# The head of an attention and expert kernel, divided anew over four engines and four blocks

## What was changed

The statistics come in four blocks of 16 tiles. z of seven groups is made on GpSimd, of seven on ScalarE and of two on VectorE; the copies out of PSUM are divided anew between ScalarE and VectorE, and the order of TensorE's work, the banks and the waits follow fixed lists. One Sqrt of a constant stands ahead of ScalarE's first real work. The first router steps run in two halves of 32 tiles. All 64 base moves go from ScalarE, in the attention loop, to GpSimd, after its last z and ahead of its first scatter. The copies `tile_before` on VectorE are gone; seven narrow products for each of two banks take the place of one wide one. Counting and placing products move ahead of the key and query projections of the next group, `finish(1)` moves behind `tile_sums`, and one sum over experts moves into `gates`. The diff, cut to its core:

```diff
-        BLOCKS = [(0, 2 * C), (2 * C, 6 * C), (6 * C, NT)]
-        DVE_GROUPS = 10
-        TURN_ORDER = [0, 1, 2, 3, 4, 5, 10, 6, 11, 7, 12, 8, 13, 9, 14, 15]
-        turn_bank = {g: 4 + at % 3 for at, g in enumerate(TURN_ORDER)}
-        lv_bank = {g: 2 * (at % 2) for at, g in enumerate(TURN_ORDER)}
+        BLOCKS = [(t0, t0 + 2 * C) for t0 in range(0, NT, 2 * C)]
+        ACT_Z, DVE_Z, POOL_Z = (0, 1, 3, 5, 8, 11, 13), (6, 14), (2, 4, 7, 9, 10, 12, 15)
+        ACT_ZT, DVE_ZT = (0, 1, 2, 3, 4, 6, 7, 8, 9, 14, 13, 12), (5, 11, 10, 15)
+        ACT_LV, DVE_LV = (0, 1, 2, 3, 5, 7, 8, 9, 10, 13, 12, 14, 15), (4, 6, 11)
+        TURN_BANKS = ((0, 3, 6, 9, 14, 15), (1, 4, 7, 11, 13), (2, 5, 8, 10, 12))
+        LV_BANKS = ((0, 2, 4, 6, 8, 11, 13, 14), (1, 3, 5, 7, 9, 10, 12, 15))
+        turn_bank = {g: 4 + at for at, line in enumerate(TURN_BANKS) for g in line}
+        lv_bank = {g: 2 * at for at, line in enumerate(LV_BANKS) for g in line}
...
+            def normalise(g):
+                pool.wait_ge(scale_ready, g // G + 1)
+                for t in range(g * G, (g + 1) * G):
+                    last = pool.tensor_scalar(rows[:, t, Z], rows[:, t, BASE], r12[:, t:t + 1], z_off[:, t:t + 1],
+                                              ALU.mult, ALU.add)
+                last.then_inc(z_pool, 1)
+
+            normalise(2)
+            normalise(4)
+            normalise(7)
...
+            normalise(9)
+            normalise(10)
+            normalise(12)
+            normalise(15)
...
+            pool.wait_ge(scale_ready, len(BLOCKS) + 1)
+            pool.wait_ge(z_act, len(ACT_Z))
+            pool.wait_ge(z_dve, len(DVE_Z))
+            pool.wait_ge(z_pool, len(POOL_Z))
+            for n in range(NG):
+                for t in range(n * G, (n + 1) * G):
+                    last = pool.tensor_scalar(rows[:, t, BASE], rows[:, t, BASE], r1p[:, t:t + 1],
+                                              base_off[:, t:t + 1], ALU.mult, ALU.add)
+                last.then_inc(base_done, 1)
...
             root(0)
-            act.wait_ge(scale_ready, 1)
             normalise(0)
             normalise(1)
             save_zT(0)
-            normalise(2)
+            normalise(3)
+            root(1)
             save_zT(1)
-            normalise(3)
             save_zT(2)
             save_zT(3)
+            save_lv(0)
+            save_lv(1)
+            normalise(5)
             act.wait_ge(w_summed, 2)
             act.activation(w_sum[:, REST], psum[:, 7, REST], ACT.Copy).then_inc(w_sum_saved, 1)
-            root(1)
-            save_lv(0)
-            act.wait_ge(scale_ready, 2)
-            normalise(4)
-            save_lv(1)
+            save_lv(2)
             save_zT(4)
-            normalise(5)
-            save_lv(2)
-            save_zT(5)
             root(2)
-            normalise(6)
+            save_zT(6)
             save_lv(3)
-            for g in range(7, DVE_GROUPS):
-                normalise(g)
-                save_zT(g - 1)
-                save_lv(g - 3)
-            save_zT(DVE_GROUPS - 1)
-            for g in range(DVE_GROUPS - 3, DVE_GROUPS):
-                save_lv(g)
+            save_zT(7)
+            normalise(8)
+            save_lv(5)
+            normalise(11)
+            save_zT(8)
+            save_lv(7)
+            save_zT(9)
+            root(3)
+            save_lv(8)
+            normalise(13)
+            save_lv(9)
+            save_zT(14)
+            save_zT(13)
+            save_lv(10)
+            save_zT(12)
+            save_lv(13)
+            save_lv(12)
+            save_lv(14)
+            save_lv(15)
...
-            def move_base(n):
-                for t in range(n * G, (n + 1) * G):
-                    last = act.activation(rows[:, t, BASE], rows[:, t, BASE], ACT.Identity,
-                                          bias=base_off[:, t:t + 1], scale=r1p[:, t:t + 1])
-                last.then_inc(base_done, 1)
...
-                if n < EARLY:
-                    for g in range(EARLY * n + 1, EARLY * (n + 1) + 1):
-                        move_base(g)
-                elif EARLY * EARLY + 1 + n - EARLY < NG:
-                    move_base(EARLY * EARLY + 1 + n - EARLY)
...
+            def batch_stats(b):
+                dve.wait_ge(x_in[b], 16)
+                for t in range(b * C, (b + 1) * C):
                     last = dve.bn_stats(stats[:, t, :], rows[:, t, BASE])
-                stat_link(last)
+                stat_put(last)
+
+            def block_variances(k):
+                ts = slice(*BLOCKS[k])
+                dve.wait_ge(stat_step, stat_count[0])
...
-            dve.wait_ge(scale_ready, len(BLOCKS))
-            for g in range(DVE_GROUPS, NG):
...
+            def shift_half(half):
+                ts = slice(half * NT // 2, (half + 1) * NT // 2)
+                part = rA[:, ts, :]
+                over_part = [P, NT // 2, E]
+                link(dve.tensor_tensor(score[:, ts, :], lv[:, ts, 0:E],
+                                       sq[:, 1, ts].unsqueeze(2).to_broadcast(over_part), ALU.mult))
+                link(dve.tensor_tensor(part, score[:, ts, :], rbt[:].unsqueeze(1).to_broadcast(over_part), ALU.add))
+                link(dve.tensor_reduce(t64[:, ts], part, AX_X, ALU.max))
+                link(dve.tensor_tensor(part, part, t64[:, ts].unsqueeze(2).to_broadcast(over_part), ALU.subtract))
+                assert half == 0 or chain[0] == SHIFTED
+                bs = slice(half * B // 2 * E, (half + 1) * B // 2 * E)
+                link(dve.tensor_reduce(by_b_e(v64[:, bs]), by_batch(part).rearrange("p b c e -> p b e c"), AX_X, ALU.max))
+                assert half == 0 or chain[0] == TOKEN_MAX
...
-                step(dve.tensor_tensor(tile_before[:].rearrange("t a k u -> t (a k) u"),
-                                       tile_sum[:].unsqueeze(2).to_broadcast([NT, K2, NT]),
-                                       before_h[0:NT, 0:NT].unsqueeze(1).to_broadcast([NT, K2, NT]), ALU.mult))
...
+                link(dve.tensor_reduce(t64[:], rC[:], AX_X, ALU.add))
...
+            batch_stats(0)
+            batch_stats(1)
+            block_variances(0)
+            batch_stats(2)
+            block_scales(0)
+            batch_stats(3)
+            router_weights()
+            block_variances(1)
+            centre_router()
+            value_weights()
+            batch_stats(4)
+            block_scales(1)
+            batch_stats(5)
+            normalise(6)
+            block_variances(2)
+            save_zT(5)
+            block_scales(2)
+            batch_stats(6)
+            save_lv(4)
+            batch_stats(7)
+            save_lv(6)
+            block_variances(3)
+            save_zT(11)
+            block_scales(3)
+            normalise(14)
+            save_zT(10)
+            save_lv(11)
+            dve.scalar_tensor_tensor(base_off[:], m_sum[:, :, 0], -0.5, rs[:, 0, :], ALU.mult, ALU.mult)
+            dve.tensor_scalar(r1p[:], rs[:, 0, :], 1.0, None, ALU.add).then_inc(scale_ready, 1)
+            dve.wait_ge(lv_act, ACT_LV.index(7) + 1)
+            dve.wait_ge(lv_dve, DVE_LV.index(6) + 1)
+            shift_half(0)
+            save_zT(15)
+            dve.wait_ge(lv_act, len(ACT_LV))
+            dve.wait_ge(lv_dve, len(DVE_LV))
+            shift_half(1)
...
-            finish(1)
             mask(2)
             tile_sums()
+            finish(1)
...
-                    pe.matmul(place, ones_h[0:NT, :], tile_before[:, a].rearrange("p k t -> p (k t)"),
-                              start=False, stop=False)
+                    for k in range(K):
+                        pe.matmul(place[:, k * NT:(k + 1) * NT],
+                                  tile_sum[:, a * K + k:a * K + k + 1].to_broadcast([NT, P]), before_h[0:NT, 0:NT],
+                                  start=False, stop=False)
...
+                if n == 2:
+                    route_counts()
                 if ahead:
                     project(n + 1, "k")
+                if n == 2:
+                    route_totals()
...
-                if n == 2:
-                    route_counts()
                 add_state(n, 0)
                 if n == 0:
                     route_sums(1)
+                if n == 2:
+                    route_places()
                 if ahead:
                     project(n + 1, "q")
                 add_state(n, 1)
...
-                if n == 2:
-                    route_places()
```

More of the change, by code:

```diff
@@ L137, in sparse_block_kernel @@
         member = sb("member", [P, 2, K, NT], BF16)
-        tile_before = sb("tile_before", [NT, 2, K, NT], BF16)
         placed = sb("placed", [P, 2, K, NT])
@@ L191, in sparse_block_kernel @@
             "rw_loaded rw_pe rw_step w_scaled w_summed w_sum_saved w_step")
-        (stat_step, var_ready, sqrt_out, scale_ready, z_act, z_dve, zT_act, zT_dve, base_done) = steps(
-            "stat_step var_ready sqrt_out scale_ready z_act z_dve zT_act zT_dve base_done")
```

(141 more changed lines are left out.)

32 lines of the change are left out of this document (removed).

## The program it belongs to

```python
# x: (8, 1024, 128), eight experts, top two
xn = layernorm(x)
# attention branch: normalises xn again, with gain and bias
a = layer_norm(xn, ln_g, ln_b)
q, k, v = split(a @ qkv_w + qkv_b)
k = k * sigmoid(a @ gate_w + gate_b)
q, k = elu(q) + 1, elu(k) + 1
attn = (q @ k^T) * lower_triangle            # per batch, 1024 x 1024
attention = (attn @ v) / (sum(q * cumsum(k)) + 1e-6)
# expert branch
scores = (xn @ router_w^T + router_b) / max(temperature, 0.1)
gates = three sinkhorn rounds over experts and over the tokens' places (axis -1, then axis -2)
top2 gates, renormalised
experts = sum over the two of gate * ((relu(xn @ wg[e]) * (xn @ wp[e])) @ wo[e])
out = x + attention + (xn + experts)
```

## The kernel as it stood

| what | value |
|---|---|
| device time, median of 3 runs (lowest to highest) | 490.15 us (487.28 to 493.24) |
| device time of the profiled execution | 491.07 us |
| span of the profiled execution | 489.0 us |
| busy: TensorE, VectorE, ScalarE, GpSimd | 386.1, 269.6, 239.4, 211.2 us |
| mean granted TensorE clock, share of full speed | 0.935 |
| first routing operation on VectorE (score) starts | 59.30 us |
| first scatter on GpSimd starts | 113.19 us |
| last scatter ends issuing | about 228.4 us |
| first expert products on TensorE | 236.02 us |

### One profiled run, no edit

How to read it: one execution, slowest core, us unless ns; L and a number is a source line. 1 busy time by engine, 2 the same in 40 slices (tenths; PEclk the granted TensorE clock), 3 DMA queues, 4 the chain that set the end, 5 groups by cost and what they waited for, 6 DMA issues and landing times.

```text
span 489.0 us, 8797 instructions
## 1 busy us (share of the span) xinstructions
PE 386.1 (79%) x2274; PEld 301.8 (62%) x2274; DVE 269.6 (55%) x749; ACT 239.4 (49%) x626; POOL 211.2 (43%) x248
## 2 busy tenths in 40 slices
PE   0457876779289889992898899998989999898891
PEld 0357634536157566671686777787767777776771
DVE  3775689966235766563254554554444545554541
ACT  0876345638157656461344544454444544453540
POOL 3220000005714536546065555556555565546563
PEclk9988978869769999998699999999999999999997
DMA  7999994001213222323755555555533444344110
GB/s 211 314 336 337 308 315 122 20 13 66 101 53 101 75 98 78 108 100 122 216 154 154 152 155 154 156 153 154 143 101 112 115 120 114 111 116 113 49 40 4
DMA packets 61085, 66.76 MB, mean 137 GB/s; under 512 B 6994, under 2 KB 55902, under 8 KB 61040
## 3 DMA queue, kind: packets, MB, share of 16 engines
q1 hardware_dynamic: 50912, 44.48, 33.4%
q0 software_dynamic: 8672, 21.19, 12.2%
q10 hardware_dynamic: 1456, 0.53, 0.5%
HBM read 26.44 MB, written 40.92 MB: 138 GB/s over the span
## 4 chain that ended last, share of the span: by engine, by line
PE 60%; DVE 13%; issue 9%; ACT 8%; another core or an unknown queue 3%; DMA 3%; POOL 2%; SPq 0%; ACTq 0%; POOLq 0%; DVEq 0%
PE psum L1231 11%; PE psum L1221 8%; PE psum L1214 6%; PE psum L1212 5%; PE psum L1213 5%; PE psum L1203 4%; PE psum L1098 4%; PE psum L1027 3%; PE psum L1070 3%; DVE h L963 3%; PE psum L1082 2%; PE psum L1056 2%; PE psum L1159 2%; ACT rows L429 2%
## 5 line engine op out<-in xcount | busy, mean ns | idle before, releaser
L376 POOL DMA_INDIRECT by_lower<-rows,slot_u x64 | 62.4, 975 | 139.6 <-DVE first_tile L869 85.6
L963 DVE TENSOR_TENSOR h<-relu,psum 128x256 f32<-128x256 f32 x140 | 58.8, 420 | 92.2 <-ACT relu L569 49.9
L383 POOL DMA_INDIRECT by_upper<-row x70 | 68.9, 984 | 62.6 <-DVE row L970 36.8
L395 POOL DMA_INDIRECT out<-row x70 | 68.8, 982 | 53.7 <-DVE row L970 30.5
L1231 PE MATMUL psum<-w_expert,hT 128*128 x560 | 87.4, 279 | 2.3 <-ACT hT L575 1.3
L569 ACT ACTIVATE relu<-psum 128x256 f32<-128x256 f32 x140 | 54.0, 386 | 67.9 <-PE psum L1214 53.1
L1231 PEld LDWEIGHTS psum<-w_expert,hT 128*128 128x128 f32 x560 | 73.6, 191 | 4.5 <-issue 4.2
L1221 PE MATMUL psum<-ident,h 128*128 128x128 f32 x280 | 55.8, 281 | 18.8 <-DVE h L963 15.1
L1212 PE MATMUL psum<-w_split,xT_high 128*128 x140 | 68.3, 488 | 0.9 <-DVE xT_low L956 0.9
L1221 PEld LDWEIGHTS psum<-ident,h 128*128 128x128 f32 x280 | 36.5, 141 | 48.5 <-DVE h L963 26.3
L970 DVE SCALAR_TENSOR_TENSOR row<-psum,row 128x128 f32<-128x128 f32 x140 | 48.5, 347 | 28.2 <-PE psum L1231 25.8
(11 more groups left out here) (206 smaller groups left out, 600.9 us busy)
## 6 DMA issues: line engine op xcount, KB each, us to landing
by_lower<-blank SPq DMA_DIRECT2D x1, 9100.0 KB, 31.9
row<-by_lower SPq DMA_DIRECT2D x70, 130.0 KB
by_upper<-blank SPq DMA_DIRECT2D x1, 9030.0 KB, 61.4
row<-by_upper SPq DMA_DIRECT2D x70, 129.0 KB
rows<-in_L_attn_x SPq DMA_DIRECT2D x8, 512.0 KB, 8.4
by_upper<-row POOLq DMA_INDIRECT x70
out<-row POOLq DMA_INDIRECT x70
w_expert<-in_L_ffn_wg SPq DMA_DIRECT2D x8, 128.0 KB, 2.1
```

What stands on the lines that cost most here:

```text
L376: pool.indirect_dma_start(by_lower, bass.IndirectOffsetOnAxis(ap=slot_u[:, t:t + 1], axis=0), rows[:, t, :], None).then_inc(scattered, 16)
L383: pool.indirect_dma_start(by_upper, bass.IndirectOffsetOnAxis(ap=row[:, q, SLOT_UP:SLOT_UP + 1].bitcast(U32), axis=0), row[:, q, 0:ROW_UP] ...
L395: pool.indirect_dma_start(out_rows, bass.IndirectOffsetOnAxis(ap=row[:, q, TOKEN:TOKEN + 1].bitcast(U32), axis=0), row[:, q, BASE], None, ...
L963: dve.tensor_tensor(h[:, n % 2, :], relu[:, n % 2, :], psum[:, n % 2, FF:2 * FF], ALU.mult)\
```

## Measured

New time over old: 0.9487, so faster.

The change made the kernel faster: 464.48 us median (460.97 to 469.78, 10 runs) against 489.57 us (486.58 to 494.13, 10 runs); the ratio is 0.9487, 95% interval 0.9444 to 0.9530, or about 25 us. The profiled execution took 463.74 us with a span of 461.3 us; before, 491.07 us and 489.0 us.

The account below looks back on a forecast made before the run. The prediction took a dependent chain, with no engine full, to bound the head and the routing. Gains of about 14 us less 3 us for slowed VectorE steps gave 490 - 14 + 3 = 479 us, range 471 to 488.

Parts of the forecast that it names:

- its sum for the head: Last 24 us of the head: ScalarE's remaining work packed to about 90% makes them about 15, 9 us saved.
- the base moves at 1.64 us: Attention loop: ScalarE's base moves leave the chain, 1.64 us at least once; 35 us of work on GpSimd.
- the 3 us taken off: Head and first routing rounds: GpSimd's work stretches some VectorE steps, 3 us lost.
- finer blocks: Head: finer blocks feed GpSimd's z work; no separate size given.
- The idle GpSimd: Head: seven of sixteen z groups, 28 tiles or 15 us of work, go to GpSimd, which is idle there.
- Half of the first router steps early, 2 us: Start of routing: running half of the first router steps early saves perhaps 2 us of steps of 0.70 us each.
- tile_before leaves the chain, 1.08 us: Routing: the tile_before product leaves the dependent chain, 1.08 us.
- the strongest way to slower: Head and first routing: some 35 two-input VectorE steps each lose 0.6 us, 21 us; about 497 us; slower by over 1% 0.09.
- The step that the prediction generalised from: VectorE's small two-input product took 0.79 us while GpSimd worked from 24.14 us, and ended with it.
- The expert loop is unchanged: Expert loop: the change leaves it as it was, with no gain or loss.

## Looking back

### Why the predicted gain was too small

The prediction said faster, 479 us, with 471 us as the lower end; the kernel took 464.48 us. The mechanisms that it counted as gains were there, but it gave the change 14 us less 3 us, and the kernels show 25 us.

**The main cause of the outcome is the shorter head.** With the new head alone (its halved first router steps included), everything else as before, the kernel took 474.9 us against 490.4 us, 15.6 of the 25 us; in the traces of the full change the first router step behind the last copy starts at 44.70 us instead of 59.30 us, 14.6 us earlier. The step of the prediction that failed first is its sum for the head: it took the last 24 us, saw ScalarE busy 13.60 us in them, packed that to 90% and got 9 us. That looks at the wrong stretch and at the wrong engine. By 34 us eight groups' values had been or were being copied out of PSUM in the changed kernel, and three in the kernel before. From there the kernel before took some 25 us for its last 13 groups, 1.9 us each, so the five groups of lead are worth 9 to 10 of the 14.6 us by this estimate: most of the gain was made ahead of the window that was looked at. And the engine that all others feed is TensorE: from 34 us on it does turns and value products with hardly a pause, busy 10.00 of 10.70 us, so what it has not done by then comes behind, at about 1.4 us for a group. Two more terms were mis-sized and are taken up below: the base moves at 1.64 us, where they were worth some 6 us, and the 3 us taken off, of which the routing shows well under 1 us.

Two things feed it, and each was taken away alone:
- **An early start.** The value weights, one VectorE step of less than 0.3 us, used to wait behind the statistics of 32 tiles (6.28 us in one piece), so TensorE's first value product came at 25.69 us instead of 19.26 us. With only this step put late again, the kernel took 469.0 us, the routing started 4 us later, and TensorE sat idle for 3.54 us ahead of that product. With three blocks as before (which includes the late weights) it took 473.8 us and, with the square roots moved ahead, 475.9 us; routing started 7.4 to 8.1 us later. The prediction mentions finer blocks only in passing, as food for GpSimd.
- **The idle GpSimd.** This was the prediction's reason, and it holds: with its z given to ScalarE and VectorE the kernel took 471.7 us, routing started 4.6 us later, ScalarE was busy 17.18 of the 18 us from 16 to 34 us and TensorE waited 4.9 us for its z, 2.7 us with GpSimd's help. The 7.4 to 8.1 us and the 4.6 us add up to most of the 14.6 us, if they add; no kernel had both taken away, and the 2 to 3 us that are left were not taken apart. Two things that the traces show may be in them. The Sqrt of a constant brings ScalarE's table load (1.28 us) from 12.13 us to 8.12 us, and its first z starts at 14.21 us instead of 14.83 us. And sixteen value products took 3.45 us in the kernel before, where the granted clock was 0.59 after a pause of 2.73 us, and sixteen take 2.02 us in the changed kernel's full stretches, where it is 1.00.

**Half of the first router steps early, 2 us.** The part behind the last copy went from 4.01 us (59.30 to 63.31) to 2.68 us (44.70 to 47.38), so 1.3 us.

**tile_before leaves the chain, 1.08 us.** Too small: from the members step to the first scatter it takes 13.13 us instead of 16.68 us. The kernels without and with this part took 474.9 and 470.4 us, with intervals that overlap. The prediction counted the removed operation and not the reordering: on TensorE the query projection and two state updates used to stand ahead of the placing products, and VectorE waited 3.18 us for these. With the placing products moved ahead, that wait is gone.

**The base moves leave ScalarE, 1.64 us at least.** Far too small: with only them back on ScalarE the kernel took 470.4 us, some 6 us more than the full change. The prediction added up the one piece of chain that it quoted. But ScalarE is one queue: twelve moves in a row, 4.71 us, stood ahead of the next group's tanh and held it by 3 us, and two more single groups of 1.64 us stood ahead of weight rounding.

**GpSimd slows VectorE, 3 us taken off.** In the routing this hardly came: from the second half of the first router steps to the end of the members step it takes 35.4 to 37.6 us in the five kernels with the base moves on GpSimd, and 35.9 and 36.9 us in the two that have the new head and the moves on ScalarE. In these collisions the loser was mostly GpSimd. Its 64 base moves in the changed kernel (min, median and maximum time of one in ns, first and last start):

```profile
L399 POOL TENSOR_SCALAR rows<-rows,r1p,base_off x64: 440/443/1422, 40.1 to 72.7; 128x128 f32<-128x128 f32 x64
```

They take 33.07 us in all (the prediction had 35 us) where 64 of the median would take 28.4 us, and nobody waits for them: the first scatter comes 19.3 us after the last. VectorE's two-input steps of 0.69 us took up to 0.80 us among them, and added up over its steps there the loss is some 0.6 us, by an estimate against the same steps at their shortest. So the strongest way to slower, 0.6 us lost on each of 35 steps, did not happen either. In the head VectorE lost more in places: four z tiles of its own took 1.74 us beside GpSimd's z, and 1.11 us without GpSimd; one small step (`base_off`) took 0.42 us, and 0.22 us without. What that cost is hidden in the gain of the head, and no kernel prices it. The Trainium skill ("SBUF — State Buffer", "SBUF: two separate sides") says that the two engines share a port pair as an exclusive lock for a whole instruction, and that a VectorE operation with two SBUF inputs contends with a GpSimd operation that reads SBUF. The trace agrees for the VectorE step of 0.92 us beside a two-input GpSimd operation of 1.00 us; for the one-input base moves it shows some 0.1 us on a VectorE step, much less than a whole move of 0.44 us, and up to 1.42 us for one move on GpSimd. The step that the prediction generalised from, 0.79 us on VectorE beside a two-input GpSimd operation of 0.99 us, was of the first kind; z and base moves have one input.

**The expert loop is unchanged.** Right: 253.0 and 253.6 us.

### What to carry to other kernels

Find the engine that all others feed, look when its first real work starts and whether it ever pauses after that; a short step that opens its work belongs ahead of any long batch on the same queue. Read the whole stage, not the last window of it. And when work leaves an in-order queue, its price is not the piece that the chain of waits shows of it, but everything that stood behind it in that queue.

### What was not expected of the hardware

In the kernel before, the changed one and all six variants one group of the attention loop, soon after the scatters have begun, stalls: from the masked scores of the fifth group to those of the sixth it takes 17.3 us before, 16.5 us after and 14.3 to 17.5 us in the experiments, where later groups take 6 to 9 us. The interval starts 10 to 14 us after the first scatter in each of them. In seven of the eight the chain of waits puts part of it down to another core or an unknown queue (4.73 us in the changed kernel). Its cause was not tried. The scatters of the changed kernel (time of one in ns, first and last start, then what ended their engine's idle time):

```profile
L408 POOL DMA_INDIRECT by_lower<-rows,slot_u x64: 954/960/1746, 92.4 to 200.4; - x64
its engine sat idle before it (us, times) until:
  issue: 34.5, 51
  DVE rows L756: 30.9, 13
```

They are not the limit over the loop: 64 of them take 62.8 us, and they wait 30.9 us for finished rows. At its end they are on the chain of waits, the last eight one behind another, 1.26 us apart. One GpSimd move of a 128x128 tile (0.44 us) costs little more than ScalarE's (1.64 us for four, 0.41 us each); VectorE's z of a tile takes 0.28 us (1.11 us for four). The Trainium skill ("GPSIMD Engine Reference", "Engine selection") gives elementwise work to VectorE and calls GpSimd's one-input operations roughly line-rate. The trace agrees on the order of the two, 0.44 us against 0.28 us; the gain here comes from GpSimd being idle.
